# Joint rows for runs that leave a pair of tiles, and counts that are added by the DMA

## The chip, the cores and the metric

The kernel runs on one core of one Trainium2 chip. The metric is device time in microseconds (us), the median of several runs. The engines are named as in the profile: PE (TensorE), PEld (its weight loads), DVE (VectorE), ACT (ScalarE), POOL (GpSimd) and SP (SyncE, which here only issues DMAs).

## The reference

A graph of 6,250 nodes with 96 features each and 100,000 edges, sorted by their target `dst`, goes through four residual layers, each followed by a layer norm. Layer 0 is a softmax aggregation over the incoming edges. Layer 1 makes a message of each edge and sums the messages per target. Layers 2 and 3 are two mean-aggregating convolutions each, so there are four such convolutions, and the change concerns them:

```python
def _sage_conv(h, src, dst, Wl, bl, Wr, num_nodes):
    agg = _mean_aggr(h, src, dst, num_nodes)   # segment_sum(h[src], dst) / max(deg, 1)
    return agg @ Wl.T + bl + h @ Wr.T
...
x = _layernorm(x + L0(x)); x = _layernorm(x + L1(x))
x = _layernorm(x + L2(x)); x = _layernorm(x + L3(x))
```

## The kernel before

Edges are worked in tiles of 512 (`TE`), 196 tiles (`ET`), each in 4 chunks (`CH`) of 128. Two passes run over the edge tiles, for layer 0 (SOFT) and layer 1 (MESSAGE). In both, POOL gathers the source rows of each chunk by an indirect DMA of 128 rows (L770). The four convolutions don't gather. They multiply by a dense matrix of edge counts, `adj`, kept in HBM as float16: for each of `NT` = 49 node tiles (targets) there are 49 blocks of 128x128 counts by source tile, and PE multiplies the blocks of a node tile with the projected features `y` (three bfloat16 parts, 288 columns), one matmul per block. Such a node tile is a *job*.

`adj` is cleared in the SOFT pass and filled by POOL with indirect DMAs that write 128 counts of 2 bytes each (a *scatter*). A scatter overwrites, so the same cell must not be written twice. Within an edge tile DVE counts how often a (source, target) pair occurs, and sends all but one of the equal edges to cells outside the matrix (`redirect`, L1674 and after). Between edge tiles the kernel uses *joint rows*: the run of edges of one target that crosses the border of two edge tiles is counted in a row of its own. There is one joint row per border, 196 rows, so `EXT` = 2 row blocks of 128. Each node tile therefore has `KB` = 51 blocks (49 sources and 2 joint), and each convolution has `JOBS` = 51 jobs: 2 joint jobs of 49 blocks, whose sums then stand as blocks 49 and 50 of `y`, and 49 jobs of 51 blocks.

The scatters run in two stretches. In the MESSAGE pass POOL's order is written out by hand: for each edge tile 4 gathers and 2 scatters (`NOW` = 2) of chunks that were counted three tiles earlier (`gather_and_scatter`, scatters at L781). So 392 of the 782 scatters are done there. Ring slot `t % 4` of the staging buffers is free again when its scatters have landed, which DVE waits for in `redirect`. After the MESSAGE pass POOL gathers 49 rows of sums (L836) and then issues the other 390 scatters (L857) in batches of 8. After a batch is issued, POOL waits until the batch before it has landed and raises `adj_ready` (L849).

Convolution 0 (L1111) runs beside these late scatters. `tile_ready` (L1535) holds for each node tile how many batches it needs; SP waits for `adj_ready` and loads the tile (L668) into one of 4 slots. Joint job 0 (L1120) stands in the middle of these jobs, joint job 1 behind the last. Then the joint columns of all tiles are loaded at once (`links`, L680), and PE adds what they bring, in packs of 4 tiles (L1138), with DVE and ACT behind it (the *link* stretch). Convolutions 1 to 3 (L1181) load whole jobs (L700) three jobs ahead, 51 matmuls each; one transpose and one projection for the next convolution stand between the matmuls in convolutions 1 and 2.

Of the kernel before, what the change touches and what calls it, by code (L numbers as in the profile page):

```python
# [17 lines left out]
P = 128  # L18
F = 96
CH = 4  # L20
TE = CH * P
# [14 lines left out]
NOW = 2  # L36
BATCH = 8

# [9 lines left out]
def joints(n_edges):  # L48

    return math.ceil(edge_tiles(n_edges) / P)  # L50

# [27 lines left out]
def build(nc, n_edges, x_in, chunk_last_in, node_rows_in, dst_cols_in, dst_before_in, dst_seq_in, src_cols_in, node_cols_in, next_row_in,  # L79
# [22 lines left out]
    JOBS = EXT + NT  # L102
    assert n_nodes < NP and EXT == 2 and TE <= 2048 and JOBS == 51 and SLOTS == 4
    PARTS_F = PARTS * F
# [3 lines left out]
    LATE = CN - EARLY  # L108
    BATCHES = math.ceil((SCATTERS - EARLY) / BATCH)
    assert LATE > 0 and SCATTERS > EARLY  # L110
    FIRST_ROUNDS = 7
    ROWS_DONE = [1 + math.ceil((min((i + 1) * P * CH, SCATTERS) - EARLY) / BATCH) for i in range(EXT)]
    assert ROWS_DONE[-1] == BATCHES + 1

    ctx = ExitStack()
    with ctx:
# [66 lines left out]

        area = sb("area", [P, max(NT * 2 * F, 2 * RING * (TE + CH * F), SLOTS * KB * P // 2)])
# [90 lines left out]
        tile_ready = sb("tile_ready", [1, NT], i32)  # L275
        links = area[:, 2 * KB * P // 2:2 * KB * P // 2 + NT * EXT * P // 2].bitcast(f16)\
            .rearrange("p (t e n) -> p t e n", t=NT, e=EXT)
# [120 lines left out]
        late_redirected = sem("late_redirected")  # L398
        late_made, adj_ready = [sem(f"late_made{b}") for b in range(2)], sem("adj_ready")
        joint_landed, links_landed, linked = sem("joint_landed"), sem("links_landed"), sem("linked")  # L400
# [98 lines left out]

        def over_first_jobs(step, eng, between):  # L500
# [4 lines left out]
            middle = head + FIRST_ROUNDS * SLOTS  # L505
            for at, rounds in ((head, FIRST_ROUNDS), (middle, (tail - middle) // SLOTS)):
                with eng.Fori(0, rounds) as u:
                    for i in range(at, at + SLOTS):
                        step(u * SLOTS + i, i % SLOTS, u + i // SLOTS)
                if at == head:  # L510
                    between()
            assert (tail - middle) % SLOTS == 0
            for j in range(tail, NT):
                step(j, j % SLOTS, j // SLOTS)
# [25 lines left out]
        def _(sp):  # L540
# [130 lines left out]
            def fill_joint(i):  # L671
                sp.wait_ge(adj_ready, ROWS_DONE[i])
# [9 lines left out]
            for q in range(1, CONVS):  # L682

                def fill(j, lane, nth):

                    if isinstance(j, int) and j < SLOTS:
                        if q > 1:
                            sp.wait_ge(conv["summed_up"], jobs_in_front(q) - (JOBS - 1 - lane) % SLOTS)
                        elif lane < EXT:
# [12 lines left out]
                over_jobs(fill, sp)  # L702
# [5 lines left out]
        def _(pool):  # L708
# [3 lines left out]
            def iota(t, pattern, step):  # L712
# [33 lines left out]
            nc.gpsimd.iota(elsewhere[:, :, :], pattern=[[P * NOW, RING], [P, NOW]], base=CELLS, channel_multiplier=1)  # L746
            nc.gpsimd.iota(joint_row[:, :], pattern=[[1, ET]], base=NP, channel_multiplier=0,
                           allow_small_or_imprecise_dtypes=True)
# [11 lines left out]
            for p, kind in enumerate(PASSES):  # L760
# [18 lines left out]
                def scatter_chunk(t, c):  # L779
                    s = t % RING  # L780
                    pool.indirect_dma_start(  # L781
                        out=adj_all, out_offset=bass.IndirectOffsetOnAxis(ap=cell_ring[:, s, c:c + 1], axis=0),
                        in_=copies_ring[:, s, c:c + 1], in_offset=None).then_inc(adj_made[s], 16)

                def scatter(t):
                    pool.wait_ge(redirected, t + 1)
                    for c in range(NOW):
# [55 lines left out]
                if kind == MESSAGE:  # L843
                    pool.wait_ge(late_redirected, 2)

                    def batch_done(i):
                        begun = sum(min(BATCH, SCATTERS - EARLY - k * BATCH) for k in range(i % 2, i + 1, 2))
                        pool.wait_ge(late_made[i % 2], 16 * begun)
                        pool.sem_inc(adj_ready, 1)  # L849
# [4 lines left out]
                    pool.sem_inc(adj_ready, 1)  # L854
                    for i in range(BATCHES):
                        for c in range(i * BATCH, min((i + 1) * BATCH, SCATTERS - EARLY)):
                            pool.indirect_dma_start(  # L857
                                out=adj_all, out_offset=bass.IndirectOffsetOnAxis(ap=cell_late[:, c:c + 1], axis=0),
                                in_=copies_late[:, c:c + 1], in_offset=None).then_inc(late_made[i % 2], 16)
                        if i:  # L860
                            batch_done(i - 1)
                    batch_done(BATCHES - 1)
                if kind == SOFT:
# [12 lines left out]
        def _(pe):  # L876
# [246 lines left out]

            over_first_jobs(sum_up_first, pe, lambda: sum_up_joint(0))
            for i in range(1, EXT):
                sum_up_joint(i)
# [24 lines left out]
            for q in range(1, CONVS):  # L1151
# [300 lines left out]
        def _(dve):  # L1452
# [69 lines left out]
            for g in range(NG):  # L1522
# [11 lines left out]
            chain.do(v.tensor_tensor(deg[0:1, 1:NT], up_to[0:1, 1:NT], bank(7, 1, NT - 1), ALU.subtract))  # L1534
            chain.do(v.tensor_scalar(tile_ready[:, :], bank(7, 1, NT), float(EARLY * P), float(BATCH * P - 1 - EARLY * P),  # L1535
                                     ALU.max, ALU.add))
            chain.do(v.tensor_scalar(tile_ready[:, :], tile_ready[:, :], (BATCH * P).bit_length() - 1, None,
                                     ALU.logical_shift_right))
            chain.do(v.tensor_scalar(tile_ready[:, :], tile_ready[:, :], 1.0, float(BATCHES + 1), ALU.add, ALU.min))
            v.tensor_scalar(has[:, :], deg[:, :], 1.0, None, ALU.min).then_inc(deg_made, 1)  # L1540
# [340 lines left out]
            over_first_jobs(hold, dve, lambda: extend(0))  # L1881
            for i in range(1, EXT):
                extend(i)
            dve.wait_ge(held, NT)

# [16 lines left out]
            for q in range(1, CONVS):  # L1902

                def finish(j, lane, nth):
                    b = lane % 2
                    acc = bank((lane + q) % 2, P, PARTS_F).rearrange("p (c f) -> p f c", f=F)
                    dve.wait_ge(conv["summed_up"], j + (jobs_in_front(q) + 1))
# [12 lines left out]
                    if q == CONVS - 1:  # L1920
                        if isinstance(k, int) and k < 2:
                            dve.wait_ge(conv["turned"], (q + 1) * NT)
                        else:

                            dve.wait_ge(out_landed[b], nth * 32 - (16 if b == lane else 0))
                    to = layer_out[:, b, :] if not q % 2 else mixed_in[:, b, :]
# [80 lines left out]
```

## Time and profile before

| | us |
|---|---|
| median of 3 runs (4440.43 to 4441.35) | 4441.08 |
| the profiled execution's own time | 4440.48 |
| its span, first to last instruction | 4438.7 |
| MESSAGE pass, from 1330 to 2765: POOL busy | 1090.33 of 1435 |
| late scatters, from 2841 to 3358: POOL busy | 382.92 of 517 |
| convolution 3, from 4121 to 4438: PE busy | 312.43 of 317 |

The chain of work that ended last is followed back from the last instruction to what released each step. A POOL piece and the "issue" behind it are one indirect DMA and the gap to the next. The time of a DMA in the chain runs from its issue to its landing.

### The profile page before, as it was taken

What the parts mean: (1) busy time and instruction counts of PE and PEld (TensorE: products, weight loads), DVE (VectorE), ACT (ScalarE), POOL (GpSimd) and SP (SyncE); (2) the same over time, 40 slices, a digit from 0 to 9 for tenths busy, and PEclk for the clock granted to TensorE, in tenths of its full rate; (3) what the DMA queues carried; (4) which work ended last, traced back from release to release, by engine and by line L of the source; (5) the groups of instructions that cost most, each with busy time, mean ns of one, the idle gap of its engine ahead of it and who ended that gap; (6) DMA issues with size and microseconds to landing.
All of it is one profiled execution on the core that took longest, in us unless ns stands there. A gap on an engine that the chain in (4) does not pass through costs nothing.

```text
span 4438.7 us, 61952 instructions
## 1 busy us (share of the span) xinstructions
PE 3122.6 (70%) x18737; PEld 2327.8 (52%) x18737; DVE 2678.4 (60%) x5868; ACT 1554.0 (35%) x3684; POOL 2499.5 (56%) x2587
## 2 busy tenths in 40 slices
PE   1666666664766665666666655395667999999999
PEld 0444444443644444544444444274446777788777
DVE  5999999998656666666666665810004444333333
ACT  1888888886333333333333333200001111111000
POOL 7777777776567777777777777777771000000000
PEclk9999999999987777777777777697789999999999
DMA  6767776765145555555555554263444666766776
GB/s 209 228 227 234 230 231 229 228 227 171 56 121 130 127 135 136 129 132 134 134 129 131 133 136 99 77 218 120 141 145 156 250 247 233 264 249 239 281 277 219
DMA packets 387597, 797.89 MB, mean 180 GB/s; under 512 B 207412, under 2 KB 264600, under 8 KB 361128
## 3 DMA queue, kind: packets, MB, share of 16 engines
q1 hardware_dynamic: 182882, 567.06, 37.7%
q0 software_dynamic: 82320, 90.28, 10.2%
q10 hardware_dynamic: 122166, 137.91, 9.4%
q8 instruction: 93, 1.52, 0.1%
q14 instruction: 136, 1.11, 0.1%
HBM read 581.03 MB, written 213.92 MB: 179 GB/s over the span
## 4 chain that ended last, share of the span: by engine, by line
POOL 33%; PE 22%; issue 11%; DVE 2%; DMA 2%; ACT 0%; DVEq 0%; ACTq 0%; POOLq 0%
PE ps L1181 20%; POOL area L770 16%; POOL adj L781 8%; POOL adj L857 8%; POOL area L836 1%; DMA adj<-out_ring 1%; PE ps L1064 1%; DMA area<-src_table,early 1%; PE ps L1056 0%; DMA area<-sums,end_row 0%; PE ps L941 0%; DVE second L1663 0%; PE ps L942 0%; PE ps L1111 0%; DMA area<-adj 0%
## 5 line engine op out<-in xcount | busy, mean ns | idle before, releaser
L770 POOL DMA_INDIRECT area<-src_table,early x784 | 752.9, 960 | 240.7 <-issue 238.9
L770 POOL DMA_INDIRECT area<-relu_table,early x784 | 740.0, 944 | 238.9 <-issue 231.9
L941 PE MATMUL ps<-ident,area 128*96 128x128 f32 x1568 | 422.7, 363 | 469.2 <-DMA area<-src_table,early 469.0
L1181 PE MATMUL ps<-second,area 128*128 128x288 bf16 x5194 | 650.7, 286 | 0.2 <-DVE second L1836 0.2
L941 PEld LDWEIGHTS ps<-ident,area 128*96 128x96 f32 x1568 | 305.3, 228 | 632.4 <-DMA area<-src_table,early 601.1
L1181 PEld LDWEIGHTS ps<-second,area 128*128 128x128 f16 x5194 | 508.3, 98 | 127.6 <-DVE second L1836 0.5
L1663 DVE SCALAR_TENSOR_TENSOR second<-second,area,ps 128x512 bf16<-128x512 f32 x784 | 537.8, 739 | 0.0
L953 PE MATMUL ps<-ident,area 96*128 96x96 f32 x2352 | 422.2, 345 | 120.4 <-ACT out_ring L1246 116.2
L1695 DVE TENSOR_TENSOR_SCAN area<-flags,area,ps 96x512 f32<-96x512 int8 x196 | 250.1, 1276 | 362.2 <-ACT dump L1234 357.5
L953 PEld LDWEIGHTS ps<-ident,area 96*128 96x128 f32 x2352 | 355.1, 208 | 212.3 <-DVE area L1724 191.1
L781 POOL DMA_INDIRECT adj<-copies_ring,cell_ring x392 | 388.7, 992 | 119.5 <-issue 118.9
L857 POOL DMA_INDIRECT adj<-out_ring x390 | 382.9, 982 | 125.9 <-issue 123.8
L1111 PE MATMUL ps<-early,area 128*128 128x288 bf16 x2401 | 340.0, 309 | 139.1 <-DMA area<-adj 139.1
L942 PE MATMUL ps<-second,area 128*96 128x128 f32 x1568 | 406.6, 353 | 0.0
L925 PE MATMUL ps<-ident,area 128*96 128x128 f32 x784 | 210.5, 424 | 251.1 <-DMA area<-relu_table,early 164.5
L1111 PEld LDWEIGHTS ps<-early,area 128*128 128x128 f16 x2401 | 251.2, 106 | 227.7 <-issue 124.8
L1230 ACT ACTIVATE ps<-ps,msg_bias 96x512 f32<-96x512 f32 x196 | 127.1, 648 | 655.9 <-PE ps L942 655.7
L1181 PE MATMUL ps<-early,area 128*128 128x288 bf16 x2597 | 331.8, 286 | 0.0
L942 PEld LDWEIGHTS ps<-second,area 128*96 128x96 f32 x1568 | 309.9, 229 | 0.0
L925 PEld LDWEIGHTS ps<-ident,area 128*96 128x96 f32 x784 | 126.2, 189 | 309.8 <-DMA area<-relu_table,early 220.7
L1181 PEld LDWEIGHTS ps<-early,area 128*128 128x128 f16 x2597 | 254.0, 98 | 63.1
L935 PE MATMUL ps<-second,w_ef_scaled 96*96 96x512 f32 x392 | 236.4, 687 | 68.9 <-ACT second L1278 68.7
(330 smaller groups left out, 4770.6 us busy)
## 6 DMA issues: line engine op xcount, KB each, us to landing
area<-adj SPq DMA_DIRECT2D x147, 1632.0 KB
area<-adj SPq DMA_DIRECT2D x55, 1568.0 KB
adj<-early SPq DMA_DIRECT2D x102, 816.0 KB
soft_sums<-out_ring ACTq DMA_DIRECT2D x196, 384.0 KB
second<-key_dram SPq DMA_DIRECT2D x98, 512.0 KB, 5.3
sums<-out_ring ACTq DMA_DIRECT2D x196, 192.0 KB
second<-caps_dram SPq DMA_DIRECT2D x98, 192.0 KB
area<-dst_table SPq DMA_DIRECT2D x392, 48.0 KB
```

The costliest lines, as they stand in the source:

```text
L770: pool.indirect_dma_start(out=src_rows[:, s, c, :], out_offset=None, in_=gather_table[p], in_offset=bass.IndirectOffsetOnAxis(ap=src_cols[ ...
L781: pool.indirect_dma_start(out=adj_all, out_offset=bass.IndirectOffsetOnAxis(ap=cell_ring[:, s, c:c + 1], axis=0), in_=copies_ring[:, s, c: ...
L857: pool.indirect_dma_start(out=adj_all, out_offset=bass.IndirectOffsetOnAxis(ap=cell_late[:, c:c + 1], axis=0), in_=copies_late[:, c:c + 1] ...
L925: last = nc.tensor.transpose(ps[0:F, s % 2, c * P:(c + 1) * P], src_rows[:, s, c, :], ident[:, :])
L935: nc.tensor.matmul(bank(s % 2, F), w_ef_scaled[:, :], h_ring[:, s % 2, :], start=True, stop=False)
L941: nc.tensor.matmul(ps[0:F, s % 2, at], src_rows[:, s, c, :], ident[:, :], start=False, stop=False)
L942: last = nc.tensor.matmul(ps[0:F, s % 2, at], dst_rows[:, s, c, :], rank_hot[:, s % 2, at], start=False, stop=c == CH - 1)
L953: last = nc.tensor.transpose(ps[:, b, c * F:(c + 1) * F], r[:, (s * CH + c) * P:(s * CH + c + 1) * P], ident[0:F, 0:F])
L1111: last = nc.tensor.matmul(bank(lane % 2, P, PARTS_F), slots[:, lane, s, :], y[:, s, :, :].rearrange("p c f -> p (c f)"), start=s == 0, sto ...
L1181: last = nc.tensor.matmul(bank(b, P, PARTS_F), slots[:, lane, s, :], y[:, s, :, :].rearrange("p c f -> p (c f)"), start=s == 0, stop=s == ...
L1663: last = v.scalar_tensor_tensor(same[:, c, :], keys[:, s, :], key[:, bass.ds(t * CH + c, 1)].bitcast(f32), around, ALU.is_equal, ALU.mult, ...
L1695: v.tensor_tensor_scan(out=slot(sum_ring, s), data0=flags[:, s, :], data1=bank(s % 2, F), initial=last_of(sum_ring, s), op0=ALU.mult, op1= ...
```

## The change

One joint row per border of *pairs* of edge tiles (`UNIT` = 2): 98 rows, so one row block in place of two. `EXT` falls from 2 to 1, `KB` from 51 to 50, `JOBS` from 51 to 50. A run that crosses the border inside a pair stays in its own row, so the two tiles of a pair may name the same cell. The first tile of a pair overwrites as before. The second tile's scatter adds to what is there (`compute_op=ALU.add`), and POOL issues it when the first tile's scatters have landed. Ring slots 0 and 1 of the MESSAGE pass hold first tiles, slots 2 and 3 second tiles, so 196 of its 392 scatters add; in the late stretch 194 of 390 do. Late scatters go by two pairs of edge tiles: the first halves of both, then the second halves, each behind a wait; `tile_ready` counts in such steps of 2,048 edges (1,024 before). The one joint job of convolution 0 stands behind the last tile.

```diff
-BATCH = 8
+UNIT = 2
+PAIR = 2
...
-    return math.ceil(edge_tiles(n_edges) / P)
+    return math.ceil(edge_tiles(n_edges) / (UNIT * P))
...
-    BATCHES = math.ceil((SCATTERS - EARLY) / BATCH)
+    UNIT_CHUNKS = UNIT * CH
+    PAIR_EDGES = PAIR * UNIT_CHUNKS * P
+    LATE_PAIRS = math.ceil((SCATTERS - EARLY) / (PAIR * UNIT_CHUNKS))
+    BATCHES = UNIT * LATE_PAIRS
...
-            over_first_jobs(fill_first, sp, lambda: fill_joint(0))
-            for i in range(1, EXT):
+            over_first_jobs(fill_first, sp)
+            for i in range(EXT):
                 fill_joint(i)
...
+                    if s < RING // UNIT:
+                        pool.indirect_dma_start(out=adj_all, out_offset=out_offset, in_=copies_ring[:, s, c:c + 1],
+                                                in_offset=None).then_inc(adj_made[s], 16)
+                    else:
+                        pool.indirect_dma_start(out=adj_all, out_offset=out_offset, in_=copies_ring[:, s, c:c + 1],
+                                                in_offset=None, compute_op=ALU.add).then_inc(adj_made[s], 16)
+
+                def tile_in_front_landed(t):
+                    if t % RING == RING // UNIT:
+                        for s in range(RING // UNIT):
+                            pool.wait_ge(adj_made[s], 16 * NOW * (t // RING + 1))
...
                 def gather_and_scatter(t):
                     wait(pool, e["turned"], t - RING + 1)
+                    if (t - 3) % RING == RING // UNIT:
+                        gather_chunks(t, range(CH))
+                        scatter(t - 3)
+                        return
...
+                    for pair in range(LATE_PAIRS):
+                        for member in range(PAIR):
+                            for c in late_columns(pair, 0, member):
+                                pool.indirect_dma_start(
+                                    out=adj_all, out_offset=bass.IndirectOffsetOnAxis(ap=cell_late[:, c:c + 1], axis=0),
+                                    in_=copies_late[:, c:c + 1], in_offset=None).then_inc(late_made[0][member], 16)
+                        if pair:
+                            batch_done(pair - 1, 1)
+                        for member in range(PAIR):
+                            late_landed(pair, 0, member)
+                            for c in late_columns(pair, 1, member):
+                                pool.indirect_dma_start(
+                                    out=adj_all, out_offset=bass.IndirectOffsetOnAxis(ap=cell_late[:, c:c + 1], axis=0),
+                                    in_=copies_late[:, c:c + 1], in_offset=None, compute_op=ALU.add)\
+                                    .then_inc(late_made[1][member], 16)
+                        batch_done(pair, 0)
+                    batch_done(LATE_PAIRS - 1, 1)
...
-                    b = (lane + q) % 2
+                    b = (lane + jobs_in_front(q)) % 2
...
-                dve.wait_ge(held, NT if i else SLOTS + 1 + FIRST_ROUNDS * SLOTS)
+                dve.wait_ge(held, NT)
...
+    next_row = np.full((ep // TE,), -1, a["dst"].dtype)
+    next_row[UNIT - 1:-1:UNIT] = node_sequence[UNIT * TE::UNIT * TE]
```

POOL in the MESSAGE pass, the two edge tiles around ring slot 2 (`adj<-copies_ring` is a scatter, `area<-src_table` a gather; `turned_e1` says that a ring slot is free for gathering). Before:

```order
L770 DMA area<-src_table,early 128x96 [waits turned_e1]
L770 DMA area<-src_table,early 128x96
L781 DMA adj<-copies_ring,cell_ring 42665984x1 [waits redirected]
L770 DMA area<-src_table,early 128x96 x2
L781 DMA adj<-copies_ring,cell_ring 42665984x1
```

And now, the last scatter of slot 1 first:

```order
L784 DMA adj<-copies_ring,cell_ring 41011200x1
L771 DMA area<-src_table,early 128x96 [waits turned_e1]
L771 DMA area<-src_table,early 128x96 x3
L787 DMA adj<-copies_ring,cell_ring 41011200x1 [waits adj_made1,adj_made0,redirected]
L787 DMA adj<-copies_ring,cell_ring 41011200x1
```

All four gathers of that edge tile moved ahead of its two scatters, which now add (L787) and wait for slots 0 and 1 (`adj_made0`, `adj_made1`).

POOL at the end of the late scatters, where the last batch has 6 chunks (`late_made...` count landings). Before:

```order
L857 DMA adj<-out_ring 42665984x1 x7
L857 DMA adj<-out_ring 42665984x1 [waits late_made0]
L857 DMA adj<-out_ring 42665984x1 x5
L116 UNCONDITIONAL_BRANCH [waits late_made1,late_made0]
```

And now:

```order
L889 DMA adj<-out_ring 41011200x1 [waits late_made01]
L889 DMA adj<-out_ring 41011200x1 x3
L881 DMA adj<-out_ring 41011200x1 [waits late_made00,late_made01]
L881 DMA adj<-out_ring 41011200x1 x3
L889 DMA adj<-out_ring 41011200x1 [waits late_made10,late_made11,late_made00]
L889 DMA adj<-out_ring 41011200x1
L117 UNCONDITIONAL_BRANCH [waits late_made01,late_made00,late_made10,late_made11]
```

The last two scatters add (L889), and stand behind a wait for the four in front of them (`late_made00`); no other scatters stand between. In all pairs before this one, four scatters of the other pair of edge tiles stand there.

PE at the start of convolution 1, its joint jobs and its first node tile. Before:

```order
L1181 MATMUL ps<-second,area 128x288 [waits reduced_conv,slot_landed1]
L1181 MATMUL ps<-second,area 128x288 x48
L1181 MATMUL ps<-second,area 128x288 [waits reduced_conv,slot_landed2]
L1181 MATMUL ps<-second,area 128x288 x48
L1181 MATMUL ps<-second,area 128x288 [waits extended_conv] x2
```

And now:

```order
L1213 MATMUL ps<-second,area 128x288 [waits reduced_conv,slot_landed1]
L1213 MATMUL ps<-second,area 128x288 x48
L1213 MATMUL ps<-second,area 128x288 [waits extended_conv]
L1213 MATMUL ps<-second,area 128x288 [waits reduced_conv,slot_landed2]
```

The second joint job is gone, the first node tile stands in its slot, and it has one joint block behind its 49.

## Rows read from the trace of the kernel before

**Rows 1.** Stages: length, busy time and count per engine, clock, DMA share, GB/s.

```profile
core 0: us, PE busy (x) PEld busy (x) DVE busy (x) ACT busy (x) POOL busy (x), PEclk, DMA share, GB/s
1330.00:2765.00 1435.00, 913.20 (x4301) 673.36 (x4301) 941.66 (x2606) 463.33 (x1122) 1090.33 (x1124) 0.74 0.52 130
2841.00:3358.00 517.00, 361.71 (x2516) 271.98 (x2517) 80.47 (x178) 13.78 (x29) 382.92 (x390) 0.83 0.45 153
4121.00:4438.00 317.00, 312.43 (x2549) 249.36 (x2549) 99.39 (x404) 15.96 (x51) 0.00 (x0) 1.00 0.73 259
```

**Rows 2.** The page's chain that ended last, shares by engine.

```profile
POOL 33%; PE 22%; issue 11%; DVE 2%; DMA 2%; ACT 0%; DVEq 0%; ACTq 0%; POOLq 0%
```

**Rows 3.** Groups by line on POOL: busy us, mean ns, idle before and its releaser.

```profile
L770 POOL DMA_INDIRECT area<-src_table,early x784 | 752.9, 960 | 240.7 <-issue 238.9 <-PE ps L942 1.8
L781 POOL DMA_INDIRECT adj<-copies_ring,cell_ring x392 | 388.7, 992 | 119.5 <-issue 118.9 <-DVE cell_ring L1679 0.6
L857 POOL DMA_INDIRECT adj<-out_ring x390 | 382.9, 982 | 125.9 <-issue 123.8 <-DMA adj<-out_ring 2.1
L836 POOL DMA_INDIRECT area<-sums,end_row x49 | 59.4, 1212 | 17.3 <-issue 13.7 <-DMA sums<-out_ring 2.7 <-DMA area<-sums,end_row 0.9
```

**Rows 4.** Waits of the MESSAGE pass: us in total, times, longest us.

```profile
DVE is_repeat L1674 <- DMA adj<-copies_ring,cell_ring: 120.4, 82, 3.2
...
POOL area L770 <- PE ps L942: 1.5, 5, 0.3
```

**Rows 5.** The late scatters' line: ns shortest/median/longest; POOL's waits for landings (us, times).

```profile
L857 POOL DMA_INDIRECT adj<-out_ring x390: 963/967/1592, 2841.0 to 3346.2; - x195
...
  DMA adj<-out_ring: 2.1, 7
```

**Rows 6.** DMA issues: scatters with little beside them, issue to landing (last number, us).

```profile
adj<-one_h,joint_cell POOLq DMA_INDIRECT x2, 2.1
```

**Rows 7.** The chain in order of time, scatters whose landing ended a wait.

```profile
2862.49 6.71 DMA adj<-out_ring
...
2957.33 6.30 DMA adj<-out_ring
```

**Rows 8.** Timeline of POOL at the end of the MESSAGE pass.

```profile
2760.69 0.97 POOL L813 DMA_INDIRECT adj<-one_h,joint_cell  x1 [0.30 <-issue]
2764.33 0.98 POOL L836 DMA_INDIRECT area<-sums,end_row  x1 [2.67 <-DMA sums<-out_ring]
```

**Rows 9.** The chain at the end of convolution 0 and the start of the link stretch.

```profile
3346.21 11.41 DMA adj<-out_ring
...
3357.68 7.88 DMA area<-adj
...
3365.61 8.49 PE ps L1111 x49
3374.10 6.02 PE ps L1120 x49
...
3382.06 1.19 PE ps L1138 x24
```

**Rows 10.** Timeline of PE, last two node tiles of convolution 0, idle time before each.

```profile
3353.34 7.82 PE L1111 MATMUL ps<-early,area 128*128 128x288 bf16 x49 [6.86 <-DMA area<-adj]
...
3365.61 8.49 PE L1111 MATMUL ps<-early,area 128*128 128x288 bf16 x49 [4.45 <-DMA area<-adj]
```

**Rows 11.** The chain in the link stretch, the same DVE step of two packs.

```profile
3394.20 0.57 DVE out_ring L1892
...
3397.97 0.57 DVE out_ring L1892
```

**Rows 12.** The chain in convolutions 1 and 3.

```profile
3453.32 5.03 PE ps L1181 x41
3460.01 5.03 PE ps L1181 x41
...
4121.02 312.44 PE ps L1181 x2549
```

More of the change, by code:

```diff
@@ L102, in build @@
     JOBS = EXT + NT
-    assert n_nodes < NP and EXT == 2 and TE <= 2048 and JOBS == 51 and SLOTS == 4
+    assert n_nodes < NP and EXT == 1 and TE <= 2048 and JOBS == 50 and SLOTS == 4
     PARTS_F = PARTS * F
@@ L108, in build @@
     LATE = CN - EARLY
-    BATCHES = math.ceil((SCATTERS - EARLY) / BATCH)
[L110 to L113, printed above, removed]
+    UNIT_CHUNKS = UNIT * CH
+    PAIR_EDGES = PAIR * UNIT_CHUNKS * P
+    LATE_PAIRS = math.ceil((SCATTERS - EARLY) / (PAIR * UNIT_CHUNKS))
+    BATCHES = UNIT * LATE_PAIRS
+    assert LATE > 0 and SCATTERS > EARLY and EARLY % UNIT_CHUNKS == 0 and RING == UNIT * CH // NOW
     ctx = ExitStack()
@@ L275, in build @@
         tile_ready = sb("tile_ready", [1, NT], i32)
-        links = area[:, 2 * KB * P // 2:2 * KB * P // 2 + NT * EXT * P // 2].bitcast(f16)\
+        LINKS_LANE = 2
+        assert NT * EXT <= KB
+        links = area[:, LINKS_LANE * KB * P // 2:LINKS_LANE * KB * P // 2 + NT * EXT * P // 2].bitcast(f16)\
             .rearrange("p (t e n) -> p t e n", t=NT, e=EXT)
@@ L398, in build @@
         late_redirected = sem("late_redirected")
-        late_made, adj_ready = [sem(f"late_made{b}") for b in range(2)], sem("adj_ready")
+        late_made = [[sem(f"late_made{b}{m}") for m in range(PAIR)] for b in range(UNIT)]
+        adj_ready = sem("adj_ready")
         joint_landed, links_landed, linked = sem("joint_landed"), sem("links_landed"), sem("linked")
@@ L498, in over_jobs, with over_first_jobs @@
                 step(j, j % SLOTS, j // SLOTS)
-        def over_first_jobs(step, eng, between):
+        def over_first_jobs(step, eng):
             head, tail = SLOTS + 1, NT - SLOTS
@@ L504, in over_first_jobs @@
                 step(j, j % SLOTS, j // SLOTS)
[L505 to L512, printed above, removed]
+            assert (tail - head) % SLOTS == 0
+            with eng.Fori(0, (tail - head) // SLOTS) as u:
+                for i in range(head, head + SLOTS):
+                    step(u * SLOTS + i, i % SLOTS, u + i // SLOTS)
             for j in range(tail, NT):
@@ L780, in scatter_chunk @@
                     s = t % RING
-                    pool.indirect_dma_start(
-                        out=adj_all, out_offset=bass.IndirectOffsetOnAxis(ap=cell_ring[:, s, c:c + 1], axis=0),
-                        in_=copies_ring[:, s, c:c + 1], in_offset=None).then_inc(adj_made[s], 16)
+                    out_offset = bass.IndirectOffsetOnAxis(ap=cell_ring[:, s, c:c + 1], axis=0)
+                    if s < RING // UNIT:
[8 more added lines that the diff above has]
+                            pool.wait_ge(adj_made[s], 16 * NOW * (t // RING + 1))
                 def scatter(t):
                     pool.wait_ge(redirected, t + 1)
+                    tile_in_front_landed(t)
                     for c in range(NOW):
@@ L844, in _, with late_columns, late_landed, batch_done @@
                     pool.wait_ge(late_redirected, 2)
-                    def batch_done(i):
-                        begun = sum(min(BATCH, SCATTERS - EARLY - k * BATCH) for k in range(i % 2, i + 1, 2))
-                        pool.wait_ge(late_made[i % 2], 16 * begun)
+                    def late_columns(pair, odd, member):
+                        at = (pair * PAIR + member) * UNIT_CHUNKS + odd * CH
+                        return range(at, min(at + CH, SCATTERS - EARLY))
+                    def late_landed(pair, odd, member):
+                        begun = sum(len(late_columns(k, odd, member)) for k in range(pair + 1))
+                        pool.wait_ge(late_made[odd][member], 16 * begun)
+                    def batch_done(pair, odd):
+                        for member in range(PAIR):
+                            late_landed(pair, odd, member)
                         pool.sem_inc(adj_ready, 1)
@@ L854, in _ @@
                     pool.sem_inc(adj_ready, 1)
[L855 to L862, printed above, removed]
+                    for pair in range(LATE_PAIRS):
[6 more added lines that the diff above has]
+                            batch_done(pair - 1, 1)
+                        for member in range(PAIR):
+                            late_landed(pair, 0, member)
[6 more added lines that the diff above has]
+                    batch_done(LATE_PAIRS - 1, 1)
                 if kind == SOFT:
@@ L1122, in sum_up_joint @@
                 last.then_inc(linked, 1)
-            over_first_jobs(sum_up_first, pe, lambda: sum_up_joint(0))
-            for i in range(1, EXT):
+            over_first_jobs(sum_up_first, pe)
+            for i in range(EXT):
                 sum_up_joint(i)
@@ L1534, in _ @@
             chain.do(v.tensor_tensor(deg[0:1, 1:NT], up_to[0:1, 1:NT], bank(7, 1, NT - 1), ALU.subtract))
-            chain.do(v.tensor_scalar(tile_ready[:, :], bank(7, 1, NT), float(EARLY * P), float(BATCH * P - 1 - EARLY * P),
+            chain.do(v.tensor_scalar(tile_ready[:, :], bank(7, 1, NT), float(EARLY * P), float(PAIR_EDGES - 1 - EARLY * P),
                                      ALU.max, ALU.add))
-            chain.do(v.tensor_scalar(tile_ready[:, :], tile_ready[:, :], (BATCH * P).bit_length() - 1, None,
+            chain.do(v.tensor_scalar(tile_ready[:, :], tile_ready[:, :], PAIR_EDGES.bit_length() - 1, None,
                                      ALU.logical_shift_right))
-            chain.do(v.tensor_scalar(tile_ready[:, :], tile_ready[:, :], 1.0, float(BATCHES + 1), ALU.add, ALU.min))
+            chain.do(v.tensor_scalar(tile_ready[:, :], tile_ready[:, :], float(UNIT), 1.0, ALU.mult, ALU.add))
+            chain.do(v.tensor_scalar(tile_ready[:, :], tile_ready[:, :], float(BATCHES + 1), None, ALU.min))
             v.tensor_scalar(has[:, :], deg[:, :], 1.0, None, ALU.min).then_inc(deg_made, 1)
@@ L1879, in extend @@
                 split(whole[:, i % 2, :], parts_of_y[0][:, NT + i, :, :], conv["extended"], i + 1)
-            over_first_jobs(hold, dve, lambda: extend(0))
-            for i in range(1, EXT):
+            over_first_jobs(hold, dve)
+            for i in range(EXT):
                 extend(i)
-            dve.wait_ge(held, NT)
             def post_pack(g):
```

19 lines of the change are left out of this document (10 added, 9 removed).

## The prediction

> **What bounds the kernel now.** I read the chain that ended last first [rows 2]: POOL with its issue gaps has 44% of the span, PE 22%. The table of stages [rows 1] says where. In the MESSAGE pass and in the late scatters POOL carries the end, in the convolutions PE. That POOL is full though it shows 76% and 74% busy is seen in its groups [rows 3]: nearly all idle time ahead of its indirect DMAs is "issue", 238.9 / 784 = 0.30 us each, so one costs 0.97 + 0.30 = 1.27 us, whatever it moves: gathers of 384-byte rows have a mean of 960 ns, scatters of 2-byte counts 982 and 992. The list of waits shows that POOL waits for nobody in the MESSAGE pass but 1.5 us for PE [rows 4], and 2.1 us in seven waits for landings in the late stretch [rows 5]. So each ns on a scatter there lengthens the kernel by a ns. Convolution 3 is matmuls without gaps: 2,549 in 312.44 us, 122.6 ns each [rows 12].
>
> **Convolutions 1 to 3: gain.** Each has 2 x 49 + 49 x 51 = 2,597 block matmuls now and 49 + 49 x 50 = 2,499 then: 98 fewer. 3 x 98 x 122.6 ns = **-36.0 us**, all on the path, since PE is busy without a gap and the transposes and projections between the matmuls stay. The loads shrink alike (51 to 50 blocks). A job of convolutions 1 and 2 takes 6.69 us now [rows 12], 6.56 then. One thing gets worse there: with 51 jobs in 4 slots the next convolution's first load started two jobs ahead of its use; with 50, the last-but-one job holds that slot, and the load starts one job ahead. A load took 7.88 us in the chain [rows 9], so PE would wait 7.88 - 6.56 = 1.3 us at two borders: **+2.6**, between 0 and 2 x (11.41 - 6.56) = 9.7 if the load is as late as the latest landing of those rows.
>
> **Convolution 0 and the link stretch.** One joint job falls out, but the one in the middle runs while POOL still scatters, so it is worth nothing; the one behind the last tile (6.02 us) stays. The link matmuls halve, yet the packs come every 3.77 us [rows 11], paced by DVE and ACT, which lose nothing; only the first pack is on the chain: half of 1.19 [rows 9], **-0.6**. One scatter of ones less, 1.27 us, is worth nothing: POOL then waits 2.67 us for the last sums anyway [rows 8], and that wait also takes in the one new uncovered landing at the pass's end (2.1 from issue [rows 6], of which 0.8 shows).
>
> **The new waits on POOL.** In the MESSAGE pass 49 waits stand after four gathers, in the late stretch 25 after four scatters of the other pair. From the issue of the scatter waited for to the add's turn there are 5 x 1.27 = 6.35 us. Plain scatters land 2.1 us after issue in quiet [rows 6], 6.3 and 6.7 beside large loads [rows 7]. So a wait costs at most 0.36 by the row of 6.71, and mostly nothing: **+1** for all (0 to 74 x 0.36 = 27). Behind the waiting POOL stand the next gathers, and PE waits for these. Landings also hold up DVE's redirect (120.4 us in 82 waits, 3.2 at most [rows 4]); POOL never waited more than 0.6 us for DVE's redirect [rows 3], so a few us more there stay hidden. If that cover were gone, each us would go to POOL's scatter.
>
> **The end of the late stretch.** The last pair has four plain scatters and two adds, with nothing between. POOL waits for a landing that was covered before: 6.71 less the 1.27 to the next issue = **+5.4** (0.8 by the row of 2.1; 10.1 by that of 11.41 [rows 9]). The final landing, the last load (7.88) and PE's 8.49 and 6.02 follow as now. Two tiles instead of one get ready with the step before; PE idles 4.45 and 6.86 us ahead of its last jobs [rows 10], which takes in the second.
>
> **The add itself.** 390 scatters add, 386 of them on the path (192 ahead of the last gather, 194 late). The trace has no adding DMA. It can't be cheaper than a plain one, since it does all that one does, so zero bounds it below. Above, the longest plain scatter took 1.592 us [rows 5], 0.61 over the mean of 982: 386 x 0.61 = +235. In between stands a gather of as many rows that took 1.212 [rows 3]: +0.23, 386 x 0.23 = +89. I take **0**: POOL's time follows neither bytes nor direction in the rows, and an add has the same 128 rows and indices; the nearest row is the plain scatter.
>
> POOL's rows show about 0.97 us for every list of 128 rows [rows 3]. The Trainium skill ("DMA: Bandwidth & Descriptors", Anatomy of one DMA, SWDGE path) holds that writing descriptors is a small part: "You can emit a lot of descriptors before the incremental cost shows up"; by that the sum stays as it is. It also says ("Collectives: The Full Stack", The bandwidth ceiling) that an add needs two source reads, with two read descriptors per piece where a copy has one. That speaks for the rival on the add below, and no run here shows either yet.
>
> **Sum.** -36.0 + 2.6 - 0.6 + 1 + 5.4 + 0 = -27.6 us on the profiled execution's 4440.5 gives 4412.9. The median of the runs stands 0.6 above it: **4413 us** (0.6% faster). Without the add's cost the bounds are 4405 (no new waits, 0.8 at the end) and 4451 (all at their upper ends, 9.7 + 27 + 10.1).
>
> **Rivals.**
> 1. *The add costs POOL more than a plain scatter.* Place: both stretches where POOL has no slack. It decides from 27.6 / 386 = 0.072 us per add. At the 0.23 of the gather row the time is 4413 + 89 = **4502**, slower than before. For it: an add must read the old count as well as write, three addresses per row in place of two, and POOL writes the lists. Against: 384-byte and 2-byte rows cost alike.
> 2. *Landings grow.* If the reading of the old counts in the same queue delays each landing by another 2.1 us (the shortest whole landing [rows 6]), one of 6.71 becomes 8.8, and the 25 late waits cost 2.5 us each: 4413 + 61 = **4474**. Against: POOL waited for landings only 2.1 us in all so far.
> 3. *The blocks don't carry the convolutions.* If loads or DVE set their pace, the gain of 36.0 is gone and the waits stay: **4449**, no change. Against: convolution 3 is one unbroken piece of PE in the chain [rows 12].
>
> **How the numbers follow.** Forecast (add within 0.05 us of a plain scatter) 0.48; rival 1 0.38; rival 2 0.08; rival 3 0.06. What a measurement can tell from no change is about 0.2%, 9 us: the forecast is faster, rival 3 the same, rival 2 slower. Rival 1 begins at 0.05 us per add and is "same" until (27.6 + 9) / 386 = 0.095: I give that 0.08 and slower 0.30. Faster 0.48, same 0.14, slower 0.38. The range begins at 4404, the lower bound less the one scatter of ones. Its upper end takes in the landings and the gather row's 4502: to 4510, which leaves out about 0.18, adds of over 0.25 us. For the forecast alone it is 4404 to 4432.
>
> **What would show it.** Right: adds of 0.96 to 1.03 us in POOL's groups; gaps of 0.30 ahead of them but for the last pair; convolution 3 with 2,451 matmuls (98 fewer) in 300.4 us; MESSAGE pass and late stretch as long as now within 10 us. Wrong: a mean of the adding line over 1.05 us, or "DMA adj" as releaser of POOL with more than some 10 us in sum; jobs whose matmuls have gaps behind loads, at the borders above all.

## The result: 4.7% slower

The changed kernel takes 4650.16 us (median of 8 runs, 4646.26 to 4652.39), the kernel before 4441.22 (median of 8 runs beside them). The ratio is 1.047, 95% interval 1.0459 to 1.0482. The profiled execution took 4648.59 us.

POOL's groups by line in the changed kernel, in the columns of [rows 3], show where it went. L784 and L881 are the plain scatters of the MESSAGE pass and of the late stretch, L787 and L889 the ones that add.

```profile
L771 POOL DMA_INDIRECT area<-src_table,early x784 | 751.5, 959 | 240.7 <-issue 236.8 <-DMA adj<-copies_ring,cell_ring 4.0
L787 POOL DMA_INDIRECT adj<-copies_ring,cell_ring x196 | 316.3, 1614 | 61.4 <-issue 57.3 <-DVE cell_ring L1712 2.1 <-DMA adj<-copies_ring,cell_ring 2.0
L889 POOL DMA_INDIRECT adj<-out_ring x194 | 304.3, 1569 | 65.8 <-issue 56.4 <-DMA adj<-out_ring 9.4
L784 POOL DMA_INDIRECT adj<-copies_ring,cell_ring x196 | 193.5, 987 | 59.7 <-issue 54.9 <-DVE cell_ring L1712 4.9
L881 POOL DMA_INDIRECT adj<-out_ring x196 | 191.2, 976 | 62.2 <-issue 61.6 <-DMA adj<-out_ring 0.6
```

An add takes 1.61 and 1.57 us, the plain scatter beside it 0.99 and 0.98. That is 196 x 0.627 + 194 x 0.593 = 123 + 115 = 238 us. The idle time ahead of all five groups is still about 0.3 us each, nearly all "issue": the new waits cost little. Nor is it a few slow adds that make the mean. The statistics of the two adding lines give shortest, median and longest (ns):

```profile
L787 POOL DMA_INDIRECT adj<-copies_ring,cell_ring x196: 1555/1623/1650, 1299.7 to 2884.0; - x196
L889 POOL DMA_INDIRECT adj<-out_ring x194: 1554/1561/1704, 2976.1 to 3583.3; - x194
```

The table of stages, in the columns of [rows 1], with the MESSAGE pass to its new end and the late scatters:

```profile
1330.00:2887.00 1557.00, 1015.89 (x4321) 741.10 (x4319) 941.91 (x2613) 472.07 (x1128) 1211.72 (x1127) 0.71 0.50 121
2964.00:3585.00 621.00, 349.06 (x2418) 262.12 (x2419) 75.86 (x170) 13.71 (x29) 495.57 (x390) 0.77 0.48 125
```

POOL is busy 121 us more in the first and 113 more in the second [rows 1]. Both stretches are longer by about as much: the first by 122, the second, from the first scatter's start to the last's, by 114 (2964.0 to 3583.3 now, 2841.0 to 3346.2 before [rows 5]). What follows the last scatter did become shorter: from its end (3346.21 + 0.97 [rows 5, 9]) to the end of the span 1091.5 us before, and 4646.8 - 3584.9 = 1061.9 now, by the chain of the changed kernel in order of time (start, duration, what):

```profile
3574.79 0.96 POOL adj L881
3575.75 5.39 issue
3581.37 1.60 POOL adj L889
3583.28 15.22 DMA adj<-out_ring
3598.59 7.50 DMA area<-adj
3606.14 7.58 PE ps L1143 x49
3613.71 6.01 PE ps L1152 x49
...
3670.69 17.19 PE ps L1213 x127
...
4341.13 300.44 PE ps L1213 x2451
```

So the gain is there, 29.6 us of it, and 238 us of adds stand against it: 238 - 29.6 = 208, and 208.9 were measured.

### The profile page after: what moved, and what is told of

Its sections match the earlier page's. It is cut to its first block and busy times, and to the rows that moved or that the text cites. A ratio compares the mean times of both kernels' runs of the same rounds, so it can differ in the third digit from the quotient of the medians.

```text
span 4646.8 us, 60911 instructions
## 1 busy us (share of the span) xinstructions
PE 3180.1 (68%) x18247; PEld 2354.7 (51%) x18247; DVE 2667.0 (57%) x5845; ACT 1560.0 (34%) x3684; POOL 2736.3 (59%) x2586
## 5 line engine op out<-in xcount | busy, mean ns | idle before, releaser
L973 PE MATMUL ps<-ident,area 128*96 128x128 f32 x1568 | 461.5, 392 | 548.6 <-DMA area<-src_table,early 548.4
L973 PEld LDWEIGHTS ps<-ident,area 128*96 128x96 f32 x1568 | 330.9, 247 | 744.7 <-DMA area<-src_table,early 730.6
L1213 PE MATMUL ps<-second,area 128*128 128x288 bf16 x4998 | 628.9, 287 | 0.2 <-DVE second L1869 0.2
L1213 PEld LDWEIGHTS ps<-second,area 128*128 128x128 f16 x4998 | 490.0, 98 | 124.0 <-DVE second L1869 0.5
L1143 PE MATMUL ps<-early,area 128*128 128x288 bf16 x2401 | 339.9, 310 | 263.8 <-DMA area<-adj 263.8
L974 PE MATMUL ps<-second,area 128*96 128x128 f32 x1568 | 440.7, 378 | 0.0
L957 PE MATMUL ps<-ident,area 128*96 128x128 f32 x784 | 210.5, 424 | 258.0 <-DMA area<-relu_table,early 174.1
L787 POOL DMA_INDIRECT adj<-copies_ring,cell_ring x196 | 316.3, 1614 | 61.4 <-issue 57.3
L889 POOL DMA_INDIRECT adj<-out_ring x194 | 304.3, 1569 | 65.8 <-issue 56.4
L974 PEld LDWEIGHTS ps<-second,area 128*96 128x96 f32 x1568 | 341.7, 251 | 0.0
L1894 DVE TENSOR_REDUCE whole<-ps 128x96 f32<-128x288 f32 x49 | 22.4, 457 | 556.1 <-PE ps L1143 556.1
L1213 PE MATMUL ps<-early,area 128*128 128x288 bf16 x2499 | 319.8, 286 | 0.0
L957 PEld LDWEIGHTS ps<-ident,area 128*96 128x96 f32 x784 | 126.1, 188 | 316.8 <-DMA area<-relu_table,early 250.0
```

The lines of the kernel that those rows point to most:

```text
L787: pool.indirect_dma_start(out=adj_all, out_offset=out_offset, in_=copies_ring[:, s, c:c + 1], in_offset=None, compute_op=ALU.add).then_inc ...
L889: pool.indirect_dma_start(out=adj_all, out_offset=bass.IndirectOffsetOnAxis(ap=cell_late[:, c:c + 1], axis=0), in_=copies_late[:, c:c + 1] ...
L957: last = nc.tensor.transpose(ps[0:F, s % 2, c * P:(c + 1) * P], src_rows[:, s, c, :], ident[:, :])
L973: nc.tensor.matmul(ps[0:F, s % 2, at], src_rows[:, s, c, :], ident[:, :], start=False, stop=False)
L974: last = nc.tensor.matmul(ps[0:F, s % 2, at], dst_rows[:, s, c, :], rank_hot[:, s % 2, at], start=False, stop=c == CH - 1)
L1143: last = nc.tensor.matmul(bank(lane % 2, P, PARTS_F), slots[:, lane, s, :], y[:, s, :, :].rearrange("p c f -> p (c f)"), start=s == 0, sto ...
```

## The experiments

The traces say that the adds are long. Four questions were left for the chip: whether this is the whole loss, whether an add is long by itself or by what it waits for, what of it scales with its rows, and whether the 36 us of the blocks can be had without it.

### The same kernel with plain scatters

```diff
-    in_=copies_ring[:, s, c:c + 1], in_offset=None, compute_op=ALU.add).then_inc(adj_made[s], 16)
+    in_=copies_ring[:, s, c:c + 1], in_offset=None).then_inc(adj_made[s], 16)
...
-    in_=copies_late[:, c:c + 1], in_offset=None, compute_op=ALU.add)
+    in_=copies_late[:, c:c + 1], in_offset=None)
```

> The changed kernel with its 390 adds written as plain scatters; order, waits and the one block of joint rows stay. It leaves out the addition: where both edge tiles of a pair name a cell, the second count overwrites the first. Theory A (the adding instruction itself holds POOL 0.6 us longer, and that is the whole loss): the two adding groups fall from 1614 and 1569 ns to those of the plain ones beside them, 987 and 976, so 196 x 0.627 + 194 x 0.593 = 238 us go, and 4650 becomes 4412. Theory B (the loss comes from the new waits and the new order): the groups fall, but idle time ahead of them and of the gathers takes their place, and the time stays above 4600. Theory C (landings of adds, not POOL's time, paced the late stretch): the MESSAGE pass shortens by 123, the late stretch by far less than 115.

Measured: 4410.25 us, against 4440.23 for the kernel before timed beside it, ratio 0.9935 (0.992 to 0.995). POOL's groups of the lines that added:

```profile
L787 POOL DMA_INDIRECT adj<-copies_ring,cell_ring x196 | 194.8, 994 | 61.4 <-issue 57.3 <-DVE cell_ring L1712 2.1 <-DMA adj<-copies_ring,cell_ring 2.0
L889 POOL DMA_INDIRECT adj<-out_ring x194 | 189.0, 974 | 66.2 <-issue 54.0 <-DMA adj<-out_ring 12.2
```

This is theory A: one argument of the DMA carries 4650.2 - 4410.3 = 240 us, where 238 were worked out. Order and waits are unchanged, and the idle time ahead of the two lines stays at 61 and 66 us, so theory B falls. The late stretch gave back its share too, 3583.3 - 2964.0 = 619 us from the first to the last scatter's start, and 3346.7 - 2839.7 = 507 here, which is against theory C.

### Adds in the kernel before

```diff
-    in_=copies_late[:, c:c + 1], in_offset=None).then_inc(late_made[i % 2], 16)
+    in_=copies_late[:, c:c + 1], in_offset=None, compute_op=ALU.add).then_inc(late_made[i % 2], 16)
```

> The kernel before, whose 390 late scatters all add onto the cleared cells; two blocks of joint rows, no new wait, no cell named by two edge tiles. Theory A (the instruction): 390 x 0.59 us more on POOL, 4441 + 230 = 4671, mean of the late line 1.57 us, idle time ahead of it still 0.30 each. Theory B (an add is dear only behind a wait, or where its cells were written shortly before): 4441 and 0.98 us.

Measured: 4661.60 us, ratio 1.0495 (1.0479 to 1.0511), 221 us more. POOL's group:

```profile
L857 POOL DMA_INDIRECT adj<-out_ring x390 | 608.6, 1561 | 121.2 <-issue 120.3 <-DMA adj<-out_ring 0.9
```

Theory A again: the adds here wait for nothing, follow each other without a pause, and go to cells that nothing wrote since they were cleared. They take 1.56 us all the same. 390 x (1561 - 982) ns = 226 us, of which 221 arrived at the end.

### How the price depends on the rows

```diff
+    in_=one_h[:, :], in_offset=None, compute_op=ALU.add).then_inc(joint_ones_made, 16)
...
+    pool.indirect_dma_start(out=ends[:, k, 0:wide], out_offset=None, in_=sums,
+                            in_offset=in_offset, compute_op=ALU.add).then_inc(ends_landed[g % 2], 16)
...
+    n = (P, P // 2, P // 4)[kind_of(i) - 3 * (kind_of(i) // 3)]
+    n = (96, 16, 8)[kind_of(i) - 3 * (kind_of(i) // 3)]
...
+    to = bass.IndirectOffsetOnAxis(ap=cell_late[0:n, c:c + 1], axis=0)
...
+    if kind_of(i) == 0:
+        pool.indirect_dma_start(out=adj_all, out_offset=to, in_=counts_in, in_offset=None).then_inc(done, 16)
...
+    elif kind_of(i) == 3:
+        pool.indirect_dma_start(out=adj_all, out_offset=to, in_=counts_in, in_offset=None, compute_op=ALU.add).then_inc(done, 16)
```

> The kernel before with its late scatters in six kinds of 8 batches or so: plain of 128, 64 and 32 rows, then adding of 128, 64 and 32 rows, each kind on a line of its own; the two scatters of joint ones in the pause behind the MESSAGE pass add, and so do the 49 gathers of 384-byte sums, onto what stands in the buffer. It leaves out the counts of the rows not sent, and its sums are not the reference's. The extra time of an add over a plain one of as many rows tells: theory A1 (POOL pays per row): 0.59 us at 128 rows, 0.30 at 64, 0.15 at 32. Theory A2 (a fixed price per instruction): 0.59 at each. Theory A3 (POOL is held up by its queue, which adds fill): the two adds in the pause take 0.98, and short adds cost no more than short plain ones. Theory A4 (by bytes): the gathers that add 384-byte rows cost far more than 0.6 over their shortest of now, 0.94; by A1 and A2 their shortest is about 1.55.

> The kernel before with its late scatters in six kinds of 8 batches or so: plain of 96, 16 and 8 rows, then adding of 96, 16 and 8 rows, each kind on its line. It leaves out the counts of the rows not sent. A plain scatter of 128 rows goes out as 16 packets, an add as 128, one for each row; at 16 rows both have 16. Measured so far is an extra of 0.60 us at 128 rows, 0.53 at 64 and 0.47 at 32. Theory A1 (the extra is the price of the packets): near 0 at 16 rows. Theory A2 (a fixed price of an adding instruction, about 0.42, and 1.1 to 1.8 ns per row on top): 0.56 at 96 rows, 0.43 to 0.45 at 16, 0.42 to 0.44 at 8. The late stretch by A2: 72 x (0.93 + 0.30) + 64 x (0.85 + 0.30) x 2 + 64 x (1.49 + 0.30) + 64 x (1.29 + 0.30) + 62 x (1.27 + 0.30) = 550 us.

The first `n` is that of the first run, the second that of the second; the adds of `one_h` and of `sums` are in the first run alone. The runs took 4523.88 and 4475.76 us, one execution each. The late stretch of the second is 3393 - 2842 = 551 us long, where A2 gave 550; that agrees so well in part by chance, since the adds of 96 rows took 1.415 us where 1.49 was in the sum, and those of 8 rows 1.323 where 1.27 was. Statistics of each line: shortest, median and longest (ns). First the plain scatters of 128, 64 and 32 rows, the adds of 128, 64 and 32, the two adds in the pause, and the gathers that add:

```profile
L867 POOL DMA_INDIRECT adj<-out_ring x72: 954/958/1581, 2861.0 to 2956.3; - x72
L869 POOL DMA_INDIRECT adj<-out_ring x64: 892/897/905, 2957.6 to 3033.3; - x64
L871 POOL DMA_INDIRECT adj<-out_ring x64: 856/863/922, 3034.5 to 3108.1; - x64
L873 POOL DMA_INDIRECT adj<-out_ring x64: 1554/1554/1630, 3109.2 to 3226.5; - x64
L875 POOL DMA_INDIRECT adj<-out_ring x64: 1419/1423/1432, 3228.3 to 3337.1; - x64
L877 POOL DMA_INDIRECT adj<-out_ring x62: 1331/1332/1376, 3338.9 to 3438.8; - x62
...
L813 POOL DMA_INDIRECT adj<-one_h,joint_cell x2: 1589/1600/1612, 2755.6 to 2757.5; - x2
...
L841 POOL DMA_INDIRECT area<-sums,end_row x49: 1531/1569/2162, 2760.8 to 2856.1; - x49
```

And the second run, plain of 96, 16 and 8 rows, then adds of 96, 16 and 8:

```profile
L864 POOL DMA_INDIRECT adj<-out_ring x72: 904/911/1471, 2842.2 to 2933.3; - x72
L866 POOL DMA_INDIRECT adj<-out_ring x64: 831/837/867, 2934.5 to 3006.5; - x64
L868 POOL DMA_INDIRECT adj<-out_ring x64: 844/849/856, 3007.7 to 3080.4; - x64
L870 POOL DMA_INDIRECT adj<-out_ring x64: 1411/1415/1500, 3081.6 to 3189.9; - x64
L872 POOL DMA_INDIRECT adj<-out_ring x64: 1276/1280/1285, 3191.7 to 3291.4; - x64
L874 POOL DMA_INDIRECT adj<-out_ring x62: 1313/1323/1391, 3293.0 to 3392.1; - x62
```

| rows | plain, ns | add, ns | extra, ns |
|---|---|---|---|
| 128 | 958 | 1554 | 596 |
| 96 | 911 | 1415 | 504 |
| 64 | 897 | 1423 | 526 |
| 32 | 863 | 1332 | 469 |
| 16 | 837 | 1280 | 443 |
| 8 | 849 | 1323 | 474 |

Most of the extra is a price per instruction: at 8 rows it is still 0.47 of the 0.60 us. So A2, with 0.12 to 0.15 us on top from few rows (8 and 16) to 128. That this part grows evenly was wrong: 96 rows cost 504 ns extra, less than 64 do, where 0.56 us was expected. What POOL does in the fixed part no run here shows. A1 (by rows, or by packets) would have left nearly nothing at 16 rows. A3 falls by the two adds in the pause, 1.60 us. A4 falls by the gathers: 384-byte rows from HBM add onto a buffer in SBUF, the core's own memory, in 1.53 us at the shortest, against 0.947 for the shortest plain one of that line before (shown further down), so neither bytes nor direction set the price.

The packets did change. In the page's DMA queues (packets, MB, share) POOL's queue is q0; first the kernel before, then the changed one:

```profile
q0 software_dynamic: 82320, 90.28, 10.2%
```

```profile
q0 software_dynamic: 125968, 90.28, 13.0%
```

43,648 more for the same bytes are 390 x 112 (128 packets of an add, one per row, less the 16 of a plain scatter), less the 32 of the one scatter of ones that went. The second of the two runs above has this line:

```profile
q0 software_dynamic: 87440, 90.22, 10.8%
```

That is 5,120 more than before, and 64 adds of 96 rows with 80 packets more each are 5,120. That leaves none for the adds of 16 and 8 rows, which still cost 443 and 474 ns extra: packets are not what POOL pays for.

### Fewer adds

```diff
-                    if s < RING // UNIT:
+                    if s != RING // UNIT or c:
...
+                            for k, c in enumerate(late_columns(pair, 1, member)):
...
+                                if k:
+                                    pool.indirect_dma_start(
+                                        out=adj_all, out_offset=out_offset, in_=copies_late[:, c:c + 1],
+                                        in_offset=None).then_inc(late_made[1][member], 16)
```

> The changed kernel, in which of a second edge tile's four chunks only the first still adds, since a run that crosses the border inside a pair ends in it; the other three are plain. 98 adds in place of 390. It leaves out part of the addition: a run that reaches beyond that chunk, as a few of the first nodes' do, loses counts. Theory A (each add costs POOL its 0.6 us, wherever it stands): 4410 (the same with no add) + 49 x 0.63 + 49 x 0.59 = 4470, still slower than before by 29. Theory B (the price is per row that is really added to, or falls when adds are not in a row): at most 4425.

Measured: 4461.42 us, ratio 1.0056 (1.004 to 1.0073), 24 us more than before where A had 29 and B a gain. The price is one per add: with plain scatters alone the kernel is 30 us faster than before, so 98 adds cost 54 us, 0.55 each; 390 cost 240, 0.61 each. Even a quarter of the adds is dearer than the blocks are worth. POOL's groups of the two lines that still add:

```profile
L787 POOL DMA_INDIRECT adj<-copies_ring,cell_ring x49 | 80.0, 1632 | 16.6 <-issue 14.0 <-DMA adj<-copies_ring,cell_ring 2.0 <-DVE cell_ring L1717 0.6
...
L895 POOL DMA_INDIRECT adj<-out_ring x49 | 78.9, 1610 | 21.1 <-issue 12.5 <-DMA adj<-out_ring 8.6
```

### The same blocks without adds

```diff
+                        front = P if t >= LONG and s % UNIT and c == 0 else 0
+                        behind = P if t >= LONG and s % UNIT == 0 and c == CH - 1 else 0
+                        around = weigh_ps[:, (CH - 1 - c) * P - front:(CH - 1 - c) * P + TE + behind]
+                        last = v.scalar_tensor_tensor(same[:, c, 0:TE + front + behind], flat[:, s * TE - front:(s + 1) * TE + behind],
+                                                      key[:, at].bitcast(f32), around, ALU.is_equal, ALU.mult,
+                                                      accum_out=copies[:, at])
```

> One block of joint rows, as in the changed kernel, but plain scatters alone, in the order of the kernel before and without the new waits. In their place DVE compares the last chunk of a pair's first edge tile with the first chunk of the second as well (columns 640 in place of 512 for one chunk in four; all chunks of both tiles in the first four pairs, whose runs are longer than a chunk), and what is equal is counted once, as within a tile. Theory A (all that the change lost was the adds on POOL; the blocks are worth 36 us): 188 x 739 x 128 / 512 ns = 35 us and some 25 us at the start more on DVE, which is busy 942 of 1435 us in that pass, so hidden but for about 6 at the start: 4441 - 36 = 4405, up to 4411. Rival (DVE's longer counting comes through to POOL): up to 60 more, 4465.

Measured: 4411.64 us, against 4440.23, ratio 0.9936 (0.9923 to 0.995). This version beats both kernels, by 0.64% and by 5.1%. DVE's line for the counting, which took 537.8 us and 739 ns before (busy us, mean ns), and the table of stages for the MESSAGE pass:

```profile
L1678 DVE SCALAR_TENSOR_TENSOR second<-second,area,ps 128x512 bf16<-128x512 f32 (+1 forms) x784 | 562.7, 770 | 0.0
```

```profile
1330.00:2765.00 1435.00, 959.03 (x4332) 703.20 (x4331) 977.45 (x2644) 471.51 (x1134) 1089.29 (x1123) 0.73 0.50 132
```

DVE is busy 977 us in the stretch in place of 942, and POOL 1089 as before [rows 1]: the counting went to an engine that had room, and the rival falls. The time is 0.6 us beyond the 4411 expected at most: of the 36 us of the blocks 28.6 arrived; why not all of them is taken up below. It holds for graphs in which, behind the first four pairs, no run has more than 128 edges on either side of the border inside a pair; others would need the wider comparison there too.

## Why the prediction was wrong, step by step

- **What bounds the kernel: right.** POOL carried both stretches: 238 us more on POOL became 208.9 more in all, with the gain behind it taken off.
- **The add itself: this step failed.** "I take **0**: POOL's time follows neither bytes nor direction in the rows, and an add has the same 128 rows and indices; the nearest row is the plain scatter." The premise held (bytes and direction don't matter, for adds either), the conclusion did not: the kind of instruction is a third thing, and no row of the kernel before has it. 386 x 0.61 = 235 us belonged in the sum: 4413 + 235 = 4648, against 4650.
- **The bounds.** The sum of that step gave 0.61 as upper bound, +235, and the range stopped at the gather's 0.23, +89. Cutting there was the second mistake. The row that I put in between was no price of a gather: the mean of 1,212 ns [rows 3] is that of two lengths, as the statistics of that line of before show.

```profile
L836 POOL DMA_INDIRECT area<-sums,end_row x49: 947/956/1592, 2764.3 to 2836.9; - x49
```

- **Rival 1** had the mechanism and the sign, at 0.38. Its price was mis-sized: 0.61 us, not 0.23. Its reason (the old count is read as well, POOL writes the lists) would fit the small part that grows with the rows; at 8 rows 0.47 us remain, and for these no run shows a reason.
- **Rivals 2 and 3: out.** POOL waited 9.4 us for landings at L889 in the changed kernel and 12.2 at the same line with plain scatters, so landings of adds didn't grow into waits of POOL. They did come later: the two adds in the pause landed 3.1 us after issue, the plain ones 2.1 [rows 6], and DVE's waits in `redirect` were 215.2 us in all, with plain scatters 109.7 and before 121.4. But POOL's waits for DVE's `cell_ring` were 0.3 us each at most, no more than the usual gap, so this stayed hidden, as forecast. The blocks do carry the convolutions: convolution 3 went from 312.44 us [rows 12] to 300.44, exactly the 98 matmuls.
- **The waits on POOL: small, as forecast.** Some 2 us in the MESSAGE pass (2.0 in one wait), and 3.8 in the late stretch besides the last pair, in eight waits that each take in a usual gap of 0.3; 1 was predicted.
- **The end of the late stretch: right.** The one uncovered wait is 3581.37 - 3575.75 = 5.6 us, less the usual gap 5.3; 5.4 was predicted. The landing behind it was 15.22 from issue where 11.41 was taken over from before [rows 9]; with plain scatters it is 13.77. What made it later was not tried.
- **The conv borders: too dear.** PE waited for no load there; behind the late stretch its list of waits has DVE and ACT alone:

```profile
PE ps L1088 <- DVE layer_out L1968: 4.5, 10, 1.2
PE ps L1115 <- ACT hidden L1433: 1.1, 2, 0.7
PE ps L1104 <- DVE out_ring L1926: 1.0, 2, 0.8
PE ps L1213 <- DVE second L1869: 0.2, 1, 0.2
```

The loads land in 6.6 us at the median, and a job takes 6.56. I had taken the load of 7.88 from the end of convolution 0.
- **Convolutions: 36.0, of which 32.6 arrived.** From the first matmul of convolution 1 to the last of convolution 3 it is 1003.65 us before and 971.09 now. Convolutions 2 and 3 gave 12.0 each; convolution 1 gave 8.5. For one thing, it started slower. Its first 127 matmuls took 17.19 us here and 15.56 in the kernel with plain scatters. The table of stages for 25 us around that start, here and then there, has a granted clock of 0.93, so a part of it at the lower of the two levels (1.2 of 2.4 GHz), and of 1.00:

```profile
3665.00:3690.00 25.00, 22.93 (x164) 17.34 (x164) 11.35 (x35) 3.43 (x9) 0.00 (x0) 0.93 0.67 251
```

```profile
3430.00:3455.00 25.00, 23.75 (x186) 18.77 (x185) 12.36 (x43) 3.49 (x10) 0.00 (x0) 1.00 0.67 246
```

Ahead of both lies the link stretch, in which PE waits for DVE and ACT pack by pack. What made the difference was not tried. It takes no adds: the version with the wider comparison has none, and its clock around that start was 0.86. For another, convolution 1 of the kernel with plain scatters, at the full clock, gave no more than 10.1 (343.2 us before, 333.1 there). "PE is busy without a gap" was a wrong reading here: PE waits for DVE's `layer_out`, which it transposes, in ten places. The first line of the list of waits above is this one in the kernel before:

```profile
PE ps L1056 <- DVE layer_out L1936: 3.4, 10, 1.2
```

Nine of the ten stand in convolution 1 and grew from 0.24 to 0.36 us each, which took 1.1 us of the gain; some 0.8 stay open.
- **All but the add**: 4413 were forecast without its cost, and the kernel with plain scatters took 4410. That it is so near is in part luck, as misses cancel: the new waits were forecast at 1 + 5.4 us, and its last scatter ended 0.5 us later than before (3347.70 against 3347.18); from there to convolution 1 it took 3.5 us longer, where 0.6 less was forecast.

The Trainium skill ("DMA: Bandwidth & Descriptors", Anatomy of one DMA) holds that many descriptors are written before their number is felt. The plain scatters agree, 849 ns at 8 rows and 958 at 128, a ns per row, and so do the adds by themselves, 1323 ns at 8 rows and 1554 at 128. What I drew from it, that an add costs no more than a plain scatter, doesn't follow: 443 ns come on top at 16 rows already. What the Trainium skill ("Collectives: The Full Stack", The bandwidth ceiling) says of two source reads is said of ReduceScatter; no run here shows what an indirect add reads.

## What to carry to other kernels

An operation that the trace has never shown has no nearest row: leave the whole stretch between its bounds in the range, above all where hundreds of them stand on an engine without slack, or measure one first. Adding in an indirect DMA cost POOL 1.55 us where writing cost 0.96, at 128 rows, and at 8 rows still 0.47 more than writing, so gather what has to be added into few DMAs, or count beforehand on an engine with room. And look at the shortest and the longest of a group before using its mean as a price.

## What the runs showed that was not expected

- The price of an indirect DMA on POOL hardly depends on its rows: 849 ns for 8, 958 for 128.
- The two lengths of the plain gathers go with DVE's work. In the kernel before, POOL's timeline (start, duration) jumps from 0.95 to 1.59:

```profile
2784.30 0.95 POOL L836 DMA_INDIRECT area<-sums,end_row  x1 [0.30 <-issue]
2785.56 1.59 POOL L836 DMA_INDIRECT area<-sums,end_row  x1 [0.30 <-issue]
```

where DVE begins a row of operations on two inputs:

```profile
2784.28 0.90 DVE L1788 TENSOR_TENSOR second<-second,rstd 128x672 f32<-128x672 f32 x1
2785.46 0.86 DVE L1813 TENSOR_TENSOR second<-area,has 128x672 f32 x1 [0.27 <-DVE second L1788]
2786.35 0.86 DVE L1814 TENSOR_TENSOR second<-second,s_row 128x672 f32<-128x672 f32 x1
```

One such operation beside it leaves a gather at 0.95 (L1788); beside two in a row gathers of that stretch take 1.40 to 1.59. The longest plain scatter of 1.592 us [rows 5], my upper bound, stands at the start of the late stretch, where DVE still has such rows; that its 0.61 equals the price of an add is chance: in the run of sizes DVE was busy 4.7 of the 118 us in which the adds of 128 rows took 1.55. The two add up: the adding gathers take 1.53 us at the shortest and 2.16 at the longest. The Trainium skill ("SBUF — State Buffer", Who interferes with whom) says that a DVE instruction with two inputs in SBUF contends with a POOL instruction that reads SBUF; these rows agree where two such instructions follow each other, with 0.45 to 0.64 us more, and show nothing of it for one alone. No run took DVE's work away, so this is read from the timelines alone.
